# Subtracting the position array inside the score accumulation: minus the identity on TensorE, a five-pass top-k on VectorE

## The chip, the cores and the metric

The kernel runs on 1 core of one Trainium2 chip. It is written engine by engine: each engine has its own list of instructions, and semaphores order them. The metric is the time of one execution in device microseconds (us). PE is TensorE, PEld its weight loads, DVE is VectorE, ACT is ScalarE, POOL is GpSimd, SP is SyncE, which here only starts transfers.

## What is computed

Four layers run one after the other on 16 images of 48 channels and 56 x 56 points. L0 is a graph layer: every point looks for its nine nearest of 784 pooled nodes, where a fixed array `rel_pos` (3136 x 784) is part of the distance. L1 is a 1x1, depthwise 3x3, 1x1 block with 288 hidden channels. L2 is a nearest-neighbour layer within 8 x 8 windows. L3 is a block with a depthwise 3x3 and a gate over the whole image. All is float32. The part that the change is about is this one of L0:

```python
inner = jnp.einsum('bcn,bcm->bnm', xn, yn)
dist = x_sq - 2.0 * inner + y_sq + rel_pos
_, nn_idx = jax.lax.top_k(-dist, K)                          # K = 9
x_j = jax.vmap(lambda feat, idx: feat[:, idx])(yf, nn_idx)
msg = jnp.max(x_j - xf[:, :, :, None], axis=-1)
```

## The kernel before

The layers are pipelined over the images. A round (`rounds`, L380) works on four images at once: L0 of image b, the head of L0 ("H": features, norms, unit vectors) of image b + 1, L1 and L2 of image b - 1 and L3 of image b - 2. There are 19 rounds. The first computes only a head, 13 in the middle are alike and hold every layer, and those at the ends leave layers out. L0 runs in 16 of them, 15 of which hold L1 as well. Each round ends with a barrier: four engines report on `arrived`, SP clears the semaphores and opens `go` (L461 to L464).

Within a round each engine runs its steps in a fixed order written out by hand as a string in `ORDER` (L149): a letter is one step of a stream, a number before it repeats it. S is a score tile on PE, K one pass of the top-k on DVE (on SP: the place where a position tile may be loaded), G the maximum over gathered nodes, M the message product, T the tail of L0 and unit vectors, a, b and p are L1's expansion, depthwise and projection, H the head, N, B, I, O, E, X, Y and Z are L2, and e, f, h, g, r and s are L3. An engine that waits holds up everything behind it in its string.

The top-k of L0 works on 25 tiles of 128 points (the last has 64). For tile t:
- SP loads 128 rows of `rel_pos` into one of two tiles `rel_tile` (`position`, L431). The load of tile t + 2 waits for the first pass of tile t (L438).
- PE multiplies 97 rows of unit vectors and norms into two PSUM banks `ps_scores`, 512 and 272 columns (`l0_scores`, L552). Each of these float32 products appears in the trace as two MATMUL instructions, each with its weight load, so a tile has four. There is one pair of banks: tile t waits for pass 1 of tile t - 1 (L556).
- DVE makes six passes (`l0_topk`, L1077). Pass 1 subtracts the position tile from the banks and writes `scores` in SBUF (L1087). The five others read that: MAX8 (L1091), FIND_INDEX8 (L1094), MATCH_REPLACE8 (L1097), MAX8 (L1100), FIND_INDEX8 (L1103).
- POOL gathers the nine nodes, nine indirect transfers per tile (L492); up to six tiles are in flight. DVE takes the maximum (L1110), PE turns it over by a product with the identity (`l0_message`, L567), ACT stores it, and a strip's tail follows when its tiles are stored.

Other lines that are named below: L627 is L1's depthwise convolution as six accumulating products with diagonal weights, L526 sums squares by a product one column wide, L653 is L2's first product with 48 rows, L707 is L2's gather by one-hot products, L721 is L3's expansion, L1173 and L1184 are L2's own top-8 passes over 64 columns, the first out of a PSUM bank and the second out of SBUF.

Of the kernel before, what the change touches and what calls it, by code (L numbers as in the profile page):

```python
# [11 lines left out]
ALU = mybir.AluOpType  # L12
# [5 lines left out]
POOLED = N // 4  # L18
# [3 lines left out]
LOWEST = -3.0e38  # L22
# [18 lines left out]
TOP_STEPS = 6  # L41
# [70 lines left out]
def steps_of_item(kind, i):  # L112
# [38 lines left out]
        "A73KH42K3I12K6I6K12I6H17K"),  # L151
    "PE": (
        "eSaebeSaebeaSebeMaSbabMaSbabMaSbabMpSaTbaMTbSa2g2TbgaMSrbrTaSMrTSpbrMaSbraSrbMraSbMHaSHbHaMSp2Hb2HMa"
        "S2Hb2Hp2HMSN2HNHMSN2TH2NTBNMSTBSN2TB2NTNTN2T3B2NTEBMSTEBNE2TETETEM3B2TEMNTBSEYTEB2NM2E2TNET3BENMTE2N"
        "SB2TYBETENTE3BE2TETEMNMTE2NSBEYBN2T3E3BTETM2E2TBEBTENTY3BE2T2EM2ETEBTB3ETYEMETET2E2TEYTET3EYTN2Bg"),
    "ACT": (
        "eaebeaebea9febeMa9hba9fbMababM9ha9fbabMpaT9fbaM9hTba2g2TbgMasbTsMasTpbMasbsasbMasbMHab2HaMp2Hb2HaM2H"
        "b2Hp2HM2HNHNHM2TNTNHNTBNTBMN2T2NTN3T2NT4BTBEMNT2E2TETE3TEMNT4BEBTMEYNTEMNENE2TENTEMNT4B2TENBNTYETET2"
        "E2TENMTMENT4BE2TNBNEYT3ETETM2E4B2TBENTNETY2TE2TENEM2E4B2TBE2T2ETEYEMETET2E2TEYTET3EYzT3Bg"),
    "DVE": (  # L160
        "ce6K8fKhKhKhKhfhKhGKhfKfhfKfhKfKfhfKhfKGhfKhfKfhKfKhfKhfKfGhKfKhfKhfKfhKfhKfGKfhfKhfKhfKfhKfKhGKhKqK"
        "3TKg6KG2K3gKs5KsG2Ks2K4T3KqKGKs6Ks2KGs5Ks4KG3KH6KGKH4KqKHKGH3KH2KGKHqH2KGK2NH4KNT3KGK3N3K3TKNK5BGK3N"
        "4K4TNKT4OGO2KXKO3T3BXBXB2XO3NG4TKXT2KN2OX3OXZGO4B3TXB2XO3NXKGKNKXK2O4T2OXKTK3BZBXBX3TX3OXG3NXKGK3ONX"
        "KO4TKXKOK3BZ2BXT2XOGO2X3TKXK3OK3N5BXKOKXZKO4TNGKOKXOTXOXOTXOXO5BTOXOGXTZO4X4O3TOXO2XO2XZX4T3XZN6e"),
# [31 lines left out]
def program(nc, x, rel, weights, vectors, out):  # L196
    ytab = nc.dram_tensor("pooled_nodes", (POOLED, C), F32, kind="Internal").ap()
    wtab = nc.dram_tensor("window_index_table", (2, WINDOWS, WIN, K), BF16, kind="Internal").ap()
    with ExitStack() as ctx:
# [15 lines left out]
        ident = sb("identity", [128, 128])  # L215
        ones = sb("ones", [128, 1])
# [194 lines left out]
        def _(sp):  # L411
# [23 lines left out]
            def topk(i):  # L435
                t, j = divmod(i, TOP_STEPS)
                if j == 0 and t + REL_SLOTS < TILES:
                    sp.wait_ge(S["topk"], i + 1)  # L438
                    position(t + REL_SLOTS)
# [71 lines left out]
        def _(pe):  # L511
# [40 lines left out]
            def l0_scores(t):  # L552

                tw = tile_width(t)
                if t >= 1:
                    pe.wait_ge(S["topk"], TOP_STEPS * (t - 1) + 1)  # L556
                for a, z in ((0, 512), (512, POOLED)):
                    last = pe.matmul(psS[0:tw, a:z], xaug[:, tokens(t)], yaug[:, a:z], start=True, stop=True)  # L558
                last.then_inc(S["scored"], 1)
# [414 lines left out]
        def _(dve):  # L974
            def setup():
# [40 lines left out]

                dve.tensor_copy(lane[:, :], lane_i[:, :])
# [59 lines left out]
            def l0_topk(i):  # L1077
# [4 lines left out]
                if j == 0:  # L1082
                    dve.wait_ge(S["scored"], t + 1)
                    dve.wait_ge(S[f"rel_landed{t % REL_SLOTS}"], 16 * (t // REL_SLOTS + 1))
                    if t >= 1:
                        dve.wait_ge(S["topk"], i)
                    dve.tensor_tensor(sc, psS[0:tw, 0:POOLED], relt[t % REL_SLOTS][0:tw, :], ALU.subtract).then_inc(  # L1087
                        S["topk"], 1)
                elif j == 1:
                    dve.wait_ge(S["topk"], i)  # L1090
                    dve.max(bt[:, 0:8], sc).then_inc(S["topk"], 1)  # L1091
                elif j == 2:
                    dve.wait_ge(S["topk"], i)
                    dve.max_index(ix[:, 0:8], bt[:, 0:8], sc).then_inc(S["topk"], 1)  # L1094
                elif j == 3:
                    dve.wait_ge(S["topk"], i)
                    dve.match_replace(sc, bt[:, 0:8], sc, LOWEST).then_inc(S["topk"], 1)  # L1097
                elif j == 4:
                    dve.wait_ge(S["topk"], i)
                    dve.max(bt[:, 8:16], sc).then_inc(S["topk"], 1)  # L1100
                else:
                    dve.wait_ge(S["topk"], i)
                    dve.max_index(ix[:, 8:16], bt[:, 8:16], sc).then_inc(S["topk"], 1)  # L1103
# [272 lines left out]
```

## Time and profile before

| | |
|---|---|
| median of the runs | 6464.51 us (6459.47 to 6469.55, 2 runs) |
| the profiled execution | 6459.89 us, span 6458.1 us |
| mean granted clock of TensorE | 0.905 of full |
| PE busy | 5690.1 us, 88% of the span |
| PEld busy | 2848.3 us, 44% |
| DVE busy | 5291.2 us, 82% |
| ACT busy | 3602.0 us, 56% |
| POOL busy | 3581.7 us, 55% |

The span runs from the first to the last instruction of the profiled execution. "Busy" is the time in which an engine ran at least one instruction; matmuls overlap, and the ends of single ones are modelled, so their starts are the safer reading. The granted clock is the share of TensorE's full clock (2.4 GHz) in a stretch; it has two levels, 1.0 and 0.5, and a mean between them stands for a mixture.

### The profile page before, as it was taken

What the parts mean: (1) busy time and instruction counts of PE and PEld (TensorE: products, weight loads), DVE (VectorE), ACT (ScalarE), POOL (GpSimd) and SP (SyncE); (2) the same over time, 40 slices, a digit from 0 to 9 for tenths busy, and PEclk for the clock granted to TensorE, in tenths of its full rate; (3) what the DMA queues carried; (4) which work ended last, traced back from release to release, by engine and by line L of the source; (5) the groups of instructions that cost most, each with busy time, mean ns of one, the idle gap of its engine ahead of it and who ended that gap; (6) DMA issues with size and microseconds to landing.
All of it is one profiled execution on the core that took longest, in us unless ns stands there. A gap on an engine that the chain in (4) does not pass through costs nothing.

```text
span 6458.1 us, 75847 instructions
## 1 busy us (share of the span) xinstructions
PE 5690.1 (88%) x22144; PEld 2848.3 (44%) x22144; DVE 5291.2 (82%) x11999; ACT 3602.0 (56%) x6567; POOL 3581.7 (55%) x3625
## 2 busy tenths in 40 slices
PE   3569999898999989899998989899898989999885
PEld 2224545454444545444454544445454544544342
DVE  4647998888898888889888888898888889898626
ACT  1122756657474655747465564747556474755545
POOL 0757656474756647374665747476574747656100
PEclk9659899989999898999989999999989899898887
DMA  1212222232223223222322322222232222222000
GB/s 27 63 37 63 49 65 56 48 72 45 67 45 69 51 49 70 44 67 44 71 52 51 66 47 67 51 65 51 54 66 45 67 49 66 49 58 59 14 14 17
DMA packets 266210, 340.97 MB, mean 53 GB/s; under 512 B 136480, under 2 KB 199584, under 8 KB 264096
## 3 DMA queue, kind: packets, MB, share of 16 engines
q1 hardware_dynamic: 143392, 239.06, 13.7%
q0 software_dynamic: 115200, 86.93, 9.6%
q10 hardware_dynamic: 7168, 9.64, 0.6%
q8 instruction: 202, 3.31, 0.2%
q14 instruction: 248, 2.03, 0.1%
HBM read 322.39 MB, written 12.95 MB: 52 GB/s over the span
## 4 chain that ended last, share of the span: by engine, by line
POOL 32%; PE 27%; issue 19%; DVE 12%; ACT 6%; DMA 4%; DVEq 0%; SPq 0%; POOLq 0%; ACTq 0%
POOL gathered_nodes L492 32%; PE ps_bank L627 7%; PE ps_bank L707 4%; PE ps_scores L558 3%; DMA gathered_nodes<-pooled_nodes,neighbours 3%; ACT l_hidden_padded L926 2%; PE ps_bank L721 2%; DVE l_tap_sums L1240 2%; PE ps_bank L526 1%; PE ps_bank L518 1%; PE ps_bank L640 1%; DVE neighbours L1103 1%; DVE layer_space L1212 1%; PE ps_l L600 1%; DVE best_scores L1100 1%
## 5 line engine op out<-in xcount | busy, mean ns | idle before, releaser
L492 POOL DMA_INDIRECT gathered_nodes<-pooled_nodes,neighbours x3600 | 3533.7, 982 | 1898.1 <-issue 1040.8
L627 PE MATMUL ps_bank<-l_hidden_padded,l_tap_diagonals 128*128 128x392 f32 (+1 forms) x3840 | 1428.0, 522 | 81.0 <-ACT l_hidden_padded L833 80.5
L707 PE MATMUL ps_bank<-one_hot,layer_space 128*96 128x288 f32 x3136 | 968.6, 433 | 119.1 <-ACT edge_space L905 57.1
L627 PEld LDWEIGHTS ps_bank<-l_hidden_padded,l_tap_diagonals 128*128 128x128 f32 x3840 | 724.4, 194 | 762.5 <-ACT l_hidden_padded L833 221.4
L843 ACT ACTIVATE layer_space<-ps_bank,bn_shift,bn_scale 128x392 f32<-128x392 f32 (+1 forms) x320 | 220.5, 689 | 1030.6 <-PE ps_bank L627 1030.6
L558 PE MATMUL ps_scores<-y_unit_augmented,x_unit_augmented 97*128 97x512 f32 (+3 forms) x1600 | 732.5, 587 | 15.7 <-DVE scores L1087 13.0
L707 PEld LDWEIGHTS ps_bank<-one_hot,layer_space 128*96 128x96 f32 x3136 | 462.8, 167 | 587.2 <-issue 323.0
L1240 DVE SCALAR_TENSOR_TENSOR l_tap_sums<-l_hidden_padded,l_taps,l_tap_sums 128x448 f32<-128x448 f32 x896 | 580.5, 676 | 4.9
L1087 DVE TENSOR_TENSOR scores<-ps_scores,rel_tile 128x784 f32<-128x784 f32 (+1 forms) x400 | 388.2, 970 | 151.7 <-PE ps_scores L558 126.5
L558 PEld LDWEIGHTS ps_scores<-y_unit_augmented,x_unit_augmented 97*128 97x128 f32 (+1 forms) x1600 | 323.3, 215 | 411.5 <-issue 311.8
L905 ACT ACTIVATE layer_space<-ps_bank,l_shift,packed_vectors 96x288 f32<-96x288 f32 x800 | 426.9, 582 | 105.3 <-PE ps_bank L707 53.5
L1110 DVE TENSOR_REDUCE gathered_max<-gathered_nodes 128x48 f32<-128x432 f32 (+1 forms) x400 | 351.2, 878 | 161.1 <-DMA gathered_nodes<-pooled_nodes,neighbours 158.7
L905 ACT ACTIVATE edge_space<-ps_bank,l_shift,packed_vectors 96x288 f32<-96x288 f32 x768 | 412.0, 583 | 107.7 <-PE ps_bank L707 97.6
L1203 DVE TENSOR_SCALAR one_hot<-x_image,lane 64x576 f32<-64x576 bf16 x784 | 387.0, 523 | 46.9 <-PE ps_bank L707 18.3
L1091 DVE MAX8 best_scores<-scores 128x8 f32<-128x784 f32 (+1 forms) x400 | 389.0, 972 | 7.6
L1100 DVE MAX8 best_scores<-scores 128x8 f32<-128x784 f32 (+1 forms) x400 | 388.4, 971 | 5.8
L1103 DVE FIND_INDEX8 neighbours<-best_scores,scores 128x8 uint32<-128x784 f32 (+1 forms) x400 | 387.1, 968 | 0.2
L1094 DVE FIND_INDEX8 neighbours<-best_scores,scores 128x8 uint32<-128x784 f32 (+1 forms) x400 | 386.7, 967 | 0.2
L1097 DVE MATCH_REPLACE8 scores<-best_scores,scores 128x784 f32<-128x784 f32 (+1 forms) x400 | 383.3, 958 | 0.9
L926 ACT ACTIVATE l_hidden_padded<-ps_bank,bn_shift,bn_scale 32x448 f32<-32x448 f32 (+1 forms) x448 | 319.0, 712 | 65.0 <-PE ps_bank L721 50.5
L484 POOL COPY features_and_messages<-l_hidden 48x3136 f32<-48x3136 f32 x16 | 47.0, 2938 | 544.3 <-SPq L463 544.3
L613 PE MATMUL ps_bank<-edge_space,packed_weights 112*128 112x392 f32 x640 | 294.0, 542 | 4.7 <-DVE edge_space L1127 3.9
(178 smaller groups left out, 8722.2 us busy)
## 6 DMA issues: line engine op xcount, KB each, us to landing
rel_tile<-rel_dram SPq DMA_DIRECT2D x384, 392.0 KB
gathered_nodes<-pooled_nodes,neighbours POOLq DMA_INDIRECT x3600
x_image<-window_index_table SPq DMA_DIRECT2D x112, 288.0 KB
x_image<-window_index_table SPq DMA_DIRECT2D x112, 216.0 KB
l_hidden<-x_dram SPq DMA_DIRECT2D x16, 588.0 KB, 6.3
x_image<-x_dram SPq DMA_DIRECT2D x16, 588.0 KB, 6.4
out_dram<-out_strip ACTq DMA_DIRECT2D x112, 84.0 KB, 2.0
rel_tile<-rel_dram SPq DMA_DIRECT2D x16, 196.0 KB
```

The source lines that it names most:

```text
L492: pool.indirect_dma_start(gath[t % FLIGHT][0:tile_width(t), k, :], None, ytab, bass.IndirectOffsetOnAxis(idx[0:tile_width(t), t, k:k + 1], ...
L558: last = pe.matmul(psS[0:tw, a:z], xaug[:, tokens(t)], yaug[:, a:z], start=True, stop=True)
L627: last = pe.matmul(bk[2 + i % 2][:, 0:(z - a) * SIDE], diag1[:, c, m, dx, :], hp[:, c, m:m + z - a, dx:dx + SIDE], start=(m == 0 and dx == ...
L707: pe.matmul(edge_bank(q)[0:2 * C, 0:HALF * K], ba[s % 2][:, u, :], oh[e % 4][:, i * HALF:(i + 1) * HALF, :], start=True, stop=True).then_i ...
L905: act.activation(ge[e % 4][:, i * HALF:(i + 1) * HALF, :].rearrange("p n k -> p (n k)"), edge_bank(q)[0:2 * C, 0:HALF * K], ACT.Gelu, scal ...
L926: act.activation(hp3[p, r0 + dr:r1 + dr, c0 + dc:c1 + dc], src, ACT.Silu, scale=inv[p, BN_E:BN_E + 1], bias=shift[p, BN_E:BN_E + 1]).then_inc(
L1087: dve.tensor_tensor(sc, psS[0:tw, 0:POOLED], relt[t % REL_SLOTS][0:tw, :], ALU.subtract).then_inc(S["topk"], 1)
L1091: dve.max(bt[:, 0:8], sc).then_inc(S["topk"], 1)
L1100: dve.max(bt[:, 8:16], sc).then_inc(S["topk"], 1)
L1103: dve.max_index(ix[:, 8:16], bt[:, 8:16], sc).then_inc(S["topk"], 1)
L1203: dve.tensor_scalar(oh[e % 4][0:WIN, :, :].rearrange("p n k -> p (n k)"), spread[part][:, at * EDGES:(at + 1) * EDGES], lane[64:128, 0:1], ...
L1240: dve.scalar_tensor_tensor(out=acc, in0=src, scalar=tap3[:, k:k + 1], in1=acc, op0=ALU.mult, op1=ALU.add).then_inc(S[f"o_summed{s % 2}"], 1)
```

## The change

- The banks hold scores minus positions when PE is done. After the two score products (now with `stop=False`), `l0_scores` waits for the position tile and adds two products, with minus the identity as weights and the position tile as the moving operand.
- `minus`, the identity times -1, is made once in DVE's setup.
- DVE's subtract is gone: five passes per tile. The first MAX8, FIND_INDEX8 and MATCH_REPLACE8 read the banks, and the replace writes `scores` in SBUF for the last two.
- The banks are therefore free after pass 3 of the tile and not after pass 1; the position tile is free when the scores are done, so SP waits for `scored`.
- The order strings of SP, PE, ACT and DVE are written anew.

```diff
-TOP_STEPS = 6
+TOP_STEPS = 5
...
     "PE": (
-        "eSaebeSaebeaSebeMaSbabMaSbabMaSbabMpSaTbaMTbSa2g2TbgaMSrbrTaSMrTSpbrMaSbraSrbMraSbMHaSHbHaMSp2Hb2HMa"
-        "S2Hb2Hp2HMSN2HNHMSN2TH2NTBNMSTBSN2TB2NTNTN2T3B2NTEBMSTEBNE2TETETEM3B2TEMNTBSEYTEB2NM2E2TNET3BENMTE2N"
-        "SB2TYBETENTE3BE2TETEMNMTE2NSBEYBN2T3E3BTETM2E2TBEBTENTY3BE2T2EM2ETEBTB3ETYEMETET2E2TEYTET3EYTN2Bg"),
+        "eSeaSebeaSebeMaebMaSbaSbMabaSbMaTbaSbpMSaMTba2g2TbaMgSbraTrbrMTraSbprMaSrbraSbMHaSbM2HaSb2HMaSpb2HMa"
+        "Sb2Hp2HMSN2HNMS2HNHS2T2NHTNBMSTNBM2TB2NSTN3BTNBM2TSTBE2NTENE2TETETE3BN2TMETEBYTBEMS2N2TENTETE3BNME2T"
+        "ESBEYBT2NETNE3B2TETEMNSTE2NE2TEBYEBTENTME3B2E2TMETBYTNBE2TE3BET2ETEMETEBYEBTET3E2TETYT7EYTN2Bg"),
...
+        minus = sb("minus_identity", [128, 128])
...
             def topk(i):
                 t, j = divmod(i, TOP_STEPS)
                 if j == 0 and t + REL_SLOTS < TILES:
-                    sp.wait_ge(S["topk"], i + 1)
+                    sp.wait_ge(S["scored"], t + 1)
                     position(t + REL_SLOTS)
...
                 if t >= 1:
-                    pe.wait_ge(S["topk"], TOP_STEPS * (t - 1) + 1)
+                    pe.wait_ge(S["topk"], TOP_STEPS * (t - 1) + 3)
                 for a, z in ((0, 512), (512, POOLED)):
-                    last = pe.matmul(psS[0:tw, a:z], xaug[:, tokens(t)], yaug[:, a:z], start=True, stop=True)
+                    pe.matmul(psS[0:tw, a:z], xaug[:, tokens(t)], yaug[:, a:z], start=True, stop=False)
+                pe.wait_ge(S[f"rel_landed{t % REL_SLOTS}"], 16 * (t // REL_SLOTS + 1))
+                for a, z in ((0, 512), (512, POOLED)):
+                    last = pe.matmul(psS[0:tw, a:z], minus[0:tw, 0:tw], relt[t % REL_SLOTS][0:tw, a:z], start=False,
+                                     stop=True)
                 last.then_inc(S["scored"], 1)
...
+                done(dve.tensor_scalar(minus[:, :], ident[:, :], -1.0, None, ALU.mult))
...
                 if j == 0:
                     dve.wait_ge(S["scored"], t + 1)
-                    dve.wait_ge(S[f"rel_landed{t % REL_SLOTS}"], 16 * (t // REL_SLOTS + 1))
                     if t >= 1:
                         dve.wait_ge(S["topk"], i)
-                    dve.tensor_tensor(sc, psS[0:tw, 0:POOLED], relt[t % REL_SLOTS][0:tw, :], ALU.subtract).then_inc(
-                        S["topk"], 1)
+                    dve.max(bt[:, 0:8], psS[0:tw, 0:POOLED]).then_inc(S["topk"], 1)
                 elif j == 1:
                     dve.wait_ge(S["topk"], i)
-                    dve.max(bt[:, 0:8], sc).then_inc(S["topk"], 1)
+                    dve.max_index(ix[:, 0:8], bt[:, 0:8], psS[0:tw, 0:POOLED]).then_inc(S["topk"], 1)
                 elif j == 2:
                     dve.wait_ge(S["topk"], i)
-                    dve.max_index(ix[:, 0:8], bt[:, 0:8], sc).then_inc(S["topk"], 1)
+                    dve.match_replace(sc, bt[:, 0:8], psS[0:tw, 0:POOLED], LOWEST).then_inc(S["topk"], 1)
                 elif j == 3:
-                    dve.wait_ge(S["topk"], i)
-                    dve.match_replace(sc, bt[:, 0:8], sc, LOWEST).then_inc(S["topk"], 1)
-                elif j == 4:
                     dve.wait_ge(S["topk"], i)
                     dve.max(bt[:, 8:16], sc).then_inc(S["topk"], 1)
                 else:
```

## Rows read from the trace of the kernel before

**Rows 1.** The profile page, part 1: busy us, share of span, instructions.

```profile
PE 5690.1 (88%) x22144; PEld 2848.3 (44%) x22144; DVE 5291.2 (82%) x11999; ACT 3602.0 (56%) x6567; POOL 3581.7 (55%) x3625
```

**Rows 2.** Windows by round: length; busy PE, PEld, DVE, ACT, POOL; PEclk; DMA; GB/s.

```profile
141.00:471.00 330.00, 192.55 (x402) 76.33 (x402) 187.79 (x289) 55.26 (x109) 216.81 (x226) 0.63 0.23 51
471.00:829.00 358.00, 331.19 (x1352) 170.83 (x1352) 289.01 (x664) 185.45 (x352) 220.95 (x226) 0.93 0.26 58
829.00:5683.00 4854.00, 4504.20 (x17993) 2272.40 (x17993) 4240.23 (x9608) 2934.27 (x5344) 2916.76 (x2939) 0.93 0.26 57
5683.00:6050.00 367.00, 332.91 (x1216) 160.84 (x1216) 319.69 (x714) 207.15 (x365) 226.25 (x226) 0.90 0.25 56
```

**Rows 3.** Windows by stage of one round, columns as in rows 2.

```profile
2698.00:2848.00 150.00, 139.30 (x383) 66.79 (x384) 135.52 (x218) 74.02 (x129) 98.90 (x98) 0.94 0.32 73
2848.00:2976.00 128.00, 127.01 (x582) 66.98 (x581) 104.25 (x266) 79.88 (x147) 93.80 (x98) 0.87 0.28 58
2976.00:3064.00 88.00, 78.30 (x415) 40.14 (x414) 83.39 (x254) 68.99 (x132) 30.61 (x32) 0.98 0.16 33
```

**Rows 4.** Timeline of PE at the round's start: start, us, work, [idle before <-releaser].

```profile
2701.37 1.83 PE L721 MATMUL ps_bank<-x_current_and_done,packed_weights 48*128 48x448 f32 x2 [5.40 <-issue]
```

**Rows 5.** Chain that ended last, within 2860 to 2880: start, us, work.

```profile
2866.61 4.71 PE ps_bank L627 x12
...
2874.28 1.32 PE ps_scores L558 x4
```

**Rows 6.** Windows, score products L558 alone: length; busy PE, PEld; then as above.

```profile
2698.00:2848.00 150.00, 22.92 (x57) 11.17 (x58) 0.94 0.32 73
2848.00:2976.00 128.00, 20.16 (x40) 8.04 (x38) 0.87 0.28 58
2976.00:3064.00 88.00, 1.53 (x4) 0.47 (x4) 0.98 0.16 33
...
829.00:5683.00 4854.00, 570.17 (x1300) 254.61 (x1300) 0.93 0.26 57
```

**Rows 7.** Windows, the subtract L1087 alone: length; busy DVE; then as above.

```profile
2698.00:2848.00 150.00, 13.60 (x14) 0.94 0.32 73
2848.00:2976.00 128.00, 8.74 (x9) 0.87 0.28 58
2976.00:3064.00 88.00, 1.93 (x2) 0.98 0.16 33
```

**Rows 8.** Line L558 in 829 to 5683: its idle and its waiters (us, times).

```profile
  DVE scores L1087: 19.6, 28
...
  DVE scores L1087: 97.1, 87
```

**Rows 9.** Timeline of PE in stage B.

```profile
2873.00 0.42 PE L567 MATMUL ps_messages<-identity,gathered_max 128*48 128x128 f32 x2
...
2892.17 1.73 PE L526 MATMUL ps_bank<-ones,squares 48*112 48x1 f32 x16
...
2911.03 2.98 PE L558 MATMUL ps_scores<-y_unit_augmented,x_unit_augmented 97*128 97x512 f32 x4
...
2918.22 1.73 PE L653 MATMUL ps_bank<-x_current_and_done,packed_weights 48*48 48x448 f32 x2
```

**Rows 10.** Windows, a stretch of stage B, columns as in rows 2.

```profile
2896.00:2932.00 36.00, 36.00 (x166) 19.96 (x165) 29.14 (x78) 23.77 (x43) 27.17 (x30) 0.62 0.31 68
```

**Rows 11.** Groups of DVE passes: shapes, count | busy us, mean ns | idle.

```profile
L1091 DVE MAX8 best_scores<-scores 128x8 f32<-128x784 f32 x384 | 373.6, 973 | 7.6
L1087 DVE TENSOR_TENSOR scores<-ps_scores,rel_tile 128x784 f32<-128x784 f32 x384 | 372.7, 971 | 151.1 <-PE ps_scores L558 126.5 <-DMA rel_tile<-rel_dram 7.2
...
L1173 DVE MAX8 window_best<-ps_bank 128x8 f32<-128x64 f32 x336 | 54.3, 216 | 25.2 <-PE ps_bank L695 25.2
...
L1184 DVE MAX8 window_best<-window_without_best 128x8 f32<-128x64 f32 x336 | 51.9, 205 | 0.0
```

**Rows 12.** Timeline of DVE, first tile of a round.

```profile
2706.15 0.97 DVE L1087 TENSOR_TENSOR scores<-ps_scores,rel_tile 128x784 f32<-128x784 f32 x1 [2.39 <-PE ps_scores L558]
```

More of the change, by code:

```diff
@@ L150 @@
     "SP": (
-        "A73KH42K3I12K6I6K12I6H17K"),
+        "A51KH50K3I5K3I5K15I6H14K"),
     "PE": (
-        "eSaebeSaebeaSebeMaSbabMaSbabMaSbabMpSaTbaMTbSa2g2TbgaMSrbrTaSMrTSpbrMaSbraSrbMraSbMHaSHbHaMSp2Hb2HMa"
-        "S2Hb2Hp2HMSN2HNHMSN2TH2NTBNMSTBSN2TB2NTNTN2T3B2NTEBMSTEBNE2TETETEM3B2TEMNTBSEYTEB2NM2E2TNET3BENMTE2N"
-        "SB2TYBETENTE3BE2TETEMNMTE2NSBEYBN2T3E3BTETM2E2TBEBTENTY3BE2T2EM2ETEBTB3ETYEMETET2E2TEYTET3EYTN2Bg"),
+        "eSeaSebeaSebeMaebMaSbaSbMabaSbMaTbaSbpMSaMTba2g2TbaMgSbraTrbrMTraSbprMaSrbraSbMHaSbM2HaSb2HMaSpb2HMa"
+        "Sb2Hp2HMSN2HNMS2HNHS2T2NHTNBMSTNBM2TB2NSTN3BTNBM2TSTBE2NTENE2TETETE3BN2TMETEBYTBEMS2N2TENTETE3BNME2T"
+        "ESBEYBT2NETNE3B2TETEMNSTE2NE2TEBYEBTENTME3B2E2TMETBYTNBE2TE3BET2ETEMETEBYEBTET3E2TETYT7EYTN2Bg"),
     "ACT": (
-        "eaebeaebea9febeMa9hba9fbMababM9ha9fbabMpaT9fbaM9hTba2g2TbgMasbTsMasTpbMasbsasbMasbMHab2HaMp2Hb2HaM2H"
-        "b2Hp2HM2HNHNHM2TNTNHNTBNTBMN2T2NTN3T2NT4BTBEMNT2E2TETE3TEMNT4BEBTMEYNTEMNENE2TENTEMNT4B2TENBNTYETET2"
-        "E2TENMTMENT4BE2TNBNEYT3ETETM2E4B2TBENTNETY2TE2TENEM2E4B2TBE2T2ETEYEMETET2E2TEYTET3EYzT3Bg"),
+        "2eae9fbeaebeaM9he9fbMaba9h9fbMababMa9fT9hbabpMaMTba2g2TbaMgbasTsbMsTasbpMa2sbsabMHabM2Hab2HaMpb2HaMb"
+        "2Hp2HMN2HM2HNH2NH3TNHTBNMTNBMN2TNTN4B3TNTBNMTENT2E2TETEN3TETE4BTEBYTMNENMN2TETENTE2TMEN4BETNBEYTNETE"
+        "2TENMTE2NTE2TE4BTEBYENTETM3E2TME4BTNYB3TNENE2TETETETEMTE4BTEBYETET3E2TETYT7EYzT3Bg"),
     "DVE": (
[L161 to L164, printed above, removed]
+        "ce4KfK5fKfKfKhfhKhK2hfGhfhfhfKfhfKfKhfhKGfhKfhfhfhfhfKfKfKhKfKhfGKhfKfhfKhfKhfKfhfGKhfKhfKhKhKgG5KqG"
+        "3K3T2KG3g5KsG2s4Ts2KG3KqsKs4KsG5KHKG4KH2KG3KH4KGqKH2KG3KHqHG4KH2N4KNHG3KT3K3NKG2K3TN2K5BK3NKG2K4TNT2"
+        "K3O4BXB3TOXOX2OGX3NKXKO4T2ONTXOXGOKXZ3B3TBXBOGOKX3NKX2K4TKOX2OXTONKX2KX3BZ2BX3TOXOGO3NKX2K2OGXN2K4TO"
+        "XKXT2OXKZ5BXOXG3TO3X3NKXK4OZN4T5BOXOTXOXTXGXT4O2XOTXZO5BOX3T5XOZ4O4TOXO6XZN6e"),
 }
```

## The prediction

> **What bounds the kernel now.** I read the busy shares first. They name two candidates, PE and DVE, and leave ACT and POOL far behind [rows 1]. Cut by round, the 13 alike rounds take 4854 us, 373.4 each, and in each PE is busy 4504.20 / 13 = 346.5 us and DVE 326.2 [rows 2]. A barrier ends every round, so each round's length is set inside it. I therefore cut one round, 2698 to 3070 us, where the work changes character [rows 3]:
> - A, to 2848: L1, the end of L3, 14 tiles' scores. PE busy 139.30 of 150, DVE 135.52. Of PE's 10.70 us of idle, 5.40 is the restart behind the barrier [rows 4].
> - B, to 2976: the end of L1, the next image's features, the start of L2, 10 tiles' scores. PE 127.01 of 128, DVE 104.25. PE alone ends last.
> - C, to 3064: L2 gathers and tails, one tile's scores. DVE 83.39 of 88, PE 78.30. DVE ends last.
>
> Is "busy" on PE real work? The chain inside B says so: every piece of it is PE's, one behind the other without a gap; twelve depthwise matmuls take 4.71 us there, a tile's four score instructions 1.32 us [rows 5]. Now the same cut for the score line alone: 22.92 us in A, 20.16 in B, 1.53 in C [rows 6]. The subtraction stands beside it: 13.60, 8.74 and 1.93 us [rows 7]. So the scores sit where PE ends last or nearly so.
>
> A rule from the Trainium skill is a rival here (*Perfetto Trace Analysis*, Identifying the Most-Contended Engine): matmul busy time misjudges PE, and the share of weight loads should be read instead. That share is 44% [rows 1], so by the page DVE, at 82%, would be the engine to relieve. The dense chain of B disagrees with that reading; the rival stands below with its own price.
>
> **What the change removes.** One pass per tile, 24.26 us of DVE a round [rows 7]. In A and B this frees an engine that is not last: DVE already spent 97.1 us of the 13 rounds waiting for PE's scores [rows 8]. Only C's two passes, 1.93 us, leave the path.
>
> **What it adds on PE.** Four more instructions per tile, over the same 784 columns, float32 like the old ones, with 128 rows in place of 97. The nearest price is the score line itself: 570.17 us for 325 tiles in the alike rounds [rows 6], 1.754 us a tile, 43.9 us a round. Bounds: 1.32 us at the full granted clock [rows 5] and 2.98 where the clock is at its lower level, 1.2 GHz [rows 9], so 33 to 74 us a round. I take the mean, because the new instructions stand directly behind the old ones and so meet the same clock. The identity as weights gives no discount: the message product, also against an identity, takes 0.42 us for two instructions of 128 columns [rows 9], 3.3 ns a column against the scores' 1.7.
>
> Stage by stage: A, 22.92 less the 5.30 us of PE idle that is not the restart, 17.6. B, 20.16 less 0.99, 19.2. C, one tile in 9.7 us of idle, nothing, and 1.93 off DVE. Together 34.9; the 13-round mean is 0.7 below this round's score time, so 34.1.
>
> **The clock.** In B it fell to a mean of 0.62 over 2896 to 2932, with PE busy all 36 us [rows 10]. Before it fell, PE ran products one column wide and 48 rows deep, and 48-row products went on in it [rows 9]. Twice the 128-column score work there may bring the full level back sooner. Bounds: nothing, and 36 x 0.38 = 13.7 us a round. I take 2, near nothing, since the narrow products all stay and the three score groups already in the stretch did not lift it. That leaves 32 us.
>
> **The other edits.** Three passes now read the banks instead of one. MAX8 over 64 columns takes 216 ns from a bank and 205 from SBUF; at 784 columns the subtract, reading a bank, took 971 and MAX8 from SBUF 973 [rows 11]. So 0 to 11 ns for each bank read more (index and replace priced like MAX8): at most 0.5 us a round for the two, in stages where DVE waits anyway; uncovered, 9 us in all. The Trainium skill speaks against it (*VectorE: DVE Perf Modes*, The TRN2 errata): 62 more cycles per instruction from PSUM, an estimate of 65 ns, 3.2 us a round. The rows bear out a sixth of that, and while PE is last the sum is the same by either.
>
> The PE wait for the banks moves from pass 1 to pass 3, about 2 us later per tile. Behind it on PE stand L1's depthwise groups and their ACT evictions. Before, DVE had five passes and its other work to cover the refill; now two passes, 2 us, and other work. In A and B PE needs longer than DVE for a tile, so DVE is ready first: nothing; uncovered, see the second rival. The new PE wait for the position tile meets loads two tiles ahead; only a round's first tile is close. There the subtraction at 2706.15 waited 2.39 us for PE's scores, not for the load [rows 12], so the load had landed within the time that PE's first two products take: nothing; if it landed last, below the 2.98 us of those products. SP's wait moves to the scores' end; behind it are later position tiles and the window-index transfers, and it now opens no later after the scores than before: nothing. The orders are re-laid, but of 25 scores 22 now stand ahead of the first L2 gather where 21 did, and 28 gathers behind the last became 30, so the load stays in A and B. The extra setup pass is under 1 us. POOL is busy 2916.76 / 13 = 224 of 373 us a round [rows 2], and a longer round only gives it slack.
>
> **Sum.** 13 alike rounds x 32 = 416. Round 471 to 829 has 26.8 us of PE idle, like them: 32. Round 5683 to 6050 has 34.1, 7 more: 25 [rows 2]. Round 141 to 471 has PE busy 192.55 of 330, so it holds 25 tiles even at 2.98 us, 75 in all; 2 for its first tile, which nothing covers, 2.98 less the pass of 0.97. Together 475, on 6459.9 us (span 6458.1): 6935 us. The runs' median is 6464.5, 0.07% above.
>
> **Rivals.**
> 1. *Packed* (0.13). The new order lets PE lose all idle but the restart: 346.5 + 33 to 43.9 + 5.4 = 385 to 396, middle 390, +17 a round: 6459.9 + 15 x 17 = 6715. For: DVE, freer, answers sooner. Against: C keeps 9.7 us of PE idle behind DVE and ACT.
> 2. *Banks held too long* (0.08). PE stands at each score for the replace. Before, it stood 19.6 us in 28 waits for the subtract [rows 8], 0.7 each; 25 such waits add 17.5: 49.5 x 15, 7200. For: two passes of cover. Against: PE's longer turn.
> 3. *Clock stays up* (0.12). The scores cost 33 and B's dip gives back 13.7: 33 - 5.3 - 1 - 1.9 - 13.7 = 11, 6459.9 + 165 = 6625. Against: the three score groups already in the dip. The Trainium skill (*TensorE: Matmul & The Clock Gate*, Part 1: The HAM clock gate) lets activity release the throttle, which is this direction; the dip, with PE busy throughout, does not bear it out so simply.
> 4. *Faster* (0.04). DVE, 326.2 us a round and last in C, sets the end throughout, and a round loses its 24.3: 6459.9 - 15 x 24.3 = 6095. The page on traces above, of the Trainium skill, points here. It needs PE to take the new work into its 26.9 us of idle a round, so under 1.08 us a tile; the cheapest row is 1.32.
>
> **How the numbers follow.** The forecast has 0.63, with its own range 6760 to 7130 (20 to 45 us a round). To hold 8 in 10 the range reaches down past the packed case and up short of the held banks: 6690 to 7130. About 2% (129 us) can be told from no change. Within it lies half of rival 3, 0.06; faster, rival 4, 0.04; slower the rest, 0.90.
>
> **What would show it.** Score line: 3200 matmuls and about 1460 us. PE's busy time near 6400 us, DVE's near 4900. Alike rounds of about 405 us, with A and B longer by 17 and 18 and C unchanged. DVE's waits for scores, now at its first MAX8, well above 97 us. The first MAX8 within 15 ns of 973. Rival 1 shows as PE idle under 12 us a round, rival 2 as PE idle at the score line on the replace, rival 3 as a mean clock above 0.97, rival 4 as rounds near 349. I would be wrong if the added pair took far less than the scores, or if the clock moved.

## The result and the profile after

| | before | after |
|---|---|---|
| median of the runs | 6464.51 us | 6756.45 us (6744.21 to 6768.69, 2 runs) |
| ratio | 1 | 1.0447 [1.0408, 1.0486] |
| profiled execution | 6459.89 us, span 6458.1 | 6768.69 us, span 6766.6 |
| mean granted clock of TensorE | 0.905 | 0.921 |

The change makes the kernel 4.5% slower. Two parts of the page of the kernel after, the busy shares and some of the costliest groups (us busy, mean ns of one; then the idle time before them and what ended it):

```profile
PE 6142.3 (91%) x23744; PEld 3119.9 (46%) x23744; DVE 4938.8 (73%) x11600; ACT 3591.0 (53%) x6567; POOL 3571.0 (53%) x3625
...
L559 PE MATMUL ps_scores<-y_unit_augmented,x_unit_augmented 97*128 97x512 f32 (+3 forms) x1600 | 733.1, 588 | 52.6 <-DVE scores L1098 49.8
L1092 DVE MAX8 best_scores<-ps_scores 128x8 f32<-128x784 f32 (+1 forms) x400 | 391.3, 978 | 489.9 <-PE ps_scores L562 485.4
...
L562 PE MATMUL ps_scores<-rel_tile,minus_identity 128*128 128x512 f32 (+3 forms) x1600 | 690.6, 559 | 4.5 <-DMA rel_tile<-rel_dram 4.5
...
L1101 DVE MAX8 best_scores<-scores 128x8 f32<-128x784 f32 (+1 forms) x400 | 388.8, 972 | 8.5
L1095 DVE FIND_INDEX8 neighbours<-best_scores,ps_scores 128x8 uint32<-128x784 f32 (+1 forms) x400 | 389.0, 973 | 0.2
L1104 DVE FIND_INDEX8 neighbours<-best_scores,scores 128x8 uint32<-128x784 f32 (+1 forms) x400 | 386.8, 967 | 0.0
L1098 DVE MATCH_REPLACE8 scores<-best_scores,ps_scores 128x784 f32<-128x784 f32 (+1 forms) x400 | 385.0, 963 | 0.0
```

DVE gave up 352 us (82 to 73% of a longer span), PE took on 452 [rows 1]. The first MAX8 now waits 485 us for the new products (L562), while PE stands 49.8 us at its scores (L559) for DVE. The windows by round of after, columns as in [rows 2], and below them the third window once more for the four score products of a tile alone:

```profile
141.00:484.00 343.00, 231.73 (x502) 100.33 (x502) 164.04 (x264) 55.09 (x109) 216.45 (x226) 0.63 0.20 49
484.00:863.00 379.00, 360.32 (x1452) 188.56 (x1452) 266.41 (x638) 184.62 (x352) 220.32 (x226) 0.94 0.23 54
863.00:5984.00 5121.00, 4865.18 (x19292) 2488.48 (x19292) 3956.99 (x9282) 2925.10 (x5343) 2909.35 (x2938) 0.95 0.23 54
5984.00:6362.00 378.00, 351.09 (x1316) 173.19 (x1316) 296.60 (x688) 205.60 (x364) 223.93 (x226) 0.95 0.23 54
...
863.00:5984.00 5121.00, 1060.33 (x2600) 0.95 0.23 54
```

The 13 alike rounds take 5121 us, 393.9 each, where they took 373.4: +20.5. The other three rounds with L0 grew by 13, 21 and 11 us. 13 x 20.5 and these make 312, against 308.5 in the span. An alike round splits as follows (before from [rows 2, 6]):

| us a round | before | after | difference |
|---|---|---|---|
| PE busy with the score group | 43.9 | 81.6 | +37.7 |
| PE busy with all else | 302.6 | 292.7 | -9.9 |
| PE idle | 26.9 | 19.7 | -7.2 |
| round | 373.4 | 393.9 | +20.5 |

The second line is the one to look at: nothing there was changed, yet it shrank, while the mean granted clock rose from 0.93 to 0.95. The depthwise line, 128 rows deep, kept its time (1154.3 us before, 1155.7 after, 13 rounds). Of the lines with fewer rows many lost, and so did L2's gather products, though 128 rows deep (779.4 to 759.6 us). Here are four PE groups of the alike rounds, before and then after (busy us, mean ns, idle):

```profile
L595 PE MATMUL ps_l<-score_map,packed_weights 48*96 48x448 f32 x364 | 198.8, 629 | 2.8 <-ACT ffn_hidden L820 2.4 <-DVE score_map L1119 0.2
L600 PE MATMUL ps_l<-ffn_hidden,packed_weights 96*48 96x448 f32 x364 | 174.8, 607 | 31.6 <-ACT ffn_hidden L820 31.6
L665 PE MATMUL ps_bank<-identity,window_norm_columns 112*65 112x112 f32 x728 | 114.9, 316 | 4.1 <-ACT window_norm_columns L876 2.5
L653 PE MATMUL ps_bank<-x_current_and_done,packed_weights 48*48 48x448 f32 x182 | 96.0, 611 | 0.0
```

```profile
L600 PE MATMUL ps_l<-score_map,packed_weights 48*96 48x448 f32 x364 | 179.9, 574 | 0.3
L605 PE MATMUL ps_l<-ffn_hidden,packed_weights 96*48 96x448 f32 x364 | 165.7, 581 | 0.0
L670 PE MATMUL ps_bank<-identity,window_norm_columns 112*65 112x112 f32 x728 | 97.4, 282 | 3.9 <-ACT window_norm_columns L881 3.9
L658 PE MATMUL ps_bank<-x_current_and_done,packed_weights 48*48 48x448 f32 x182 | 86.4, 555 | 0.0
```

The trace also records when the granted clock stood at which level. Laid over PE's busy time, it gives 48.9 us an alike round at the lower level before and 40.1 after; outside the score group 37.1 and 19.1. Count busy time at the lower level by half, and the lines outside the group take 284.1 and 283.1 us: 9.0 of the 9.9 us are the clock. Counted so, the score group grew from 38.0 to 71.1, by 33.1 us, 1.32 a tile.

Where in the round did the 20 us go? Three first starts cut a round in both traces. First two lines of before (which are not among its rows above), then three of after; each gives the durations in ns (least, median, most) and the first and last start:

```profile
L518 PE MATMUL ps_bank<-l_hidden,packed_weights x14: 536/554/573, 2846.0 to 2889.0; 48*48 48x448 f32 x14
L707 PE MATMUL ps_bank<-one_hot,layer_space x196: 403/406/795, 2932.1 to 3065.5; 128*96 128x288 f32 x196
```

```profile
L726 PE MATMUL ps_bank<-x_current_and_done,packed_weights x14: 536/640/1107, 2840.7 to 2876.6; 48*128 48x448 f32 x14
L519 PE MATMUL ps_bank<-l_hidden,packed_weights x14: 535/555/574, 2994.1 to 3049.4; 48*48 48x448 f32 x14
L712 PE MATMUL ps_bank<-one_hot,layer_space x196: 403/407/484, 3100.9 to 3228.9; 128*96 128x288 f32 x196
```

From the first L3 product (2701.4 before, [rows 4]) to the first head product: 144.6 before, 153.4 after, +8.8. From there to the first L2 gather: 86.1 and 106.8, +20.7. The gathers themselves: 133.4 and 128.0, -5.4. (This round grew by more than the mean of 20.5.) The new strings moved work between the stretches, so these are not prices of stages: 14 tiles' scores stood in the first stretch before and 12 do after, 7 and 10 in the second, and 12 depthwise products moved along. The loss is ahead of the gathers, and the second stretch has no idle of PE in either kernel (busy 86.10 of 86.10 us and 106.80 of 106.80). Some pieces of the chain of after, within 2980 to 3040 (start, us, work):

```profile
2986.68 1.32 PE ps_scores L559 x4
2988.00 1.32 PE ps_scores L562 x4
2989.32 4.51 PE ps_bank L632 x12
```

The new products stand behind the scores in the chain and take the same 1.32 us.

### The profile page after: what moved, and what is told of

It is laid out like the page before. It is cut to its first block, busy times and chain, and to the rows that moved or that the text cites. A ratio compares the mean times of both kernels' runs of the same rounds, so it can differ in the third digit from the quotient of the medians.

```text
span 6766.6 us, 78632 instructions
## 1 busy us (share of the span) xinstructions
PE 6142.3 (91%) x23744; PEld 3119.9 (46%) x23744; DVE 4938.8 (73%) x11600; ACT 3591.0 (53%) x6567; POOL 3571.0 (53%) x3625
## 4 chain that ended last, share of the span: by engine, by line
PE 67%; POOL 10%; DVE 8%; ACT 7%; issue 7%; DMA 2%; DVEq 0%; SPq 0%; POOLq 0%; ACTq 0%
PE ps_bank L632 14%; PE ps_bank L712 10%; POOL gathered_nodes L493 10%; PE ps_scores L559 7%; PE ps_scores L562 7%; PE ps_bank L645 3%; PE ps_l L600 2%; DVE l_tap_sums L1241 2%; PE ps_bank L618 2%; PE ps_bank L690 2%; PE ps_l L605 2%; PE ps_bank L527 2%; PE ps_l L541 2%; PE ps_bank L663 2%; PE ps_bank L658 1%
## 5 line engine op out<-in xcount | busy, mean ns | idle before, releaser
L712 PE MATMUL ps_bank<-one_hot,layer_space 128*96 128x288 f32 x3136 | 949.7, 426 | 71.6 <-ACT layer_space L910 31.4
L559 PE MATMUL ps_scores<-y_unit_augmented,x_unit_augmented 97*128 97x512 f32 (+3 forms) x1600 | 733.1, 588 | 52.6 <-DVE scores L1098 49.8
L1092 DVE MAX8 best_scores<-ps_scores 128x8 f32<-128x784 f32 (+1 forms) x400 | 391.3, 978 | 489.9 <-PE ps_scores L562 485.4
L712 PEld LDWEIGHTS ps_bank<-one_hot,layer_space 128*96 128x96 f32 x3136 | 452.5, 164 | 531.0 <-issue 321.4
L562 PE MATMUL ps_scores<-rel_tile,minus_identity 128*128 128x512 f32 (+3 forms) x1600 | 690.6, 559 | 4.5 <-DMA rel_tile<-rel_dram 4.5
L559 PEld LDWEIGHTS ps_scores<-y_unit_augmented,x_unit_augmented 97*128 97x128 f32 (+1 forms) x1600 | 323.9, 215 | 423.5 <-issue 285.5
L562 PEld LDWEIGHTS ps_scores<-rel_tile,minus_identity 128*128 128x128 f32 (+1 forms) x1600 | 345.9, 217 | 295.8 <-issue 245.1
L1204 DVE TENSOR_SCALAR one_hot<-x_image,lane 64x576 f32<-64x576 bf16 x784 | 388.4, 523 | 50.6 <-DMA x_image<-window_index_table 23.3
L1101 DVE MAX8 best_scores<-scores 128x8 f32<-128x784 f32 (+1 forms) x400 | 388.8, 972 | 8.5
L1095 DVE FIND_INDEX8 neighbours<-best_scores,ps_scores 128x8 uint32<-128x784 f32 (+1 forms) x400 | 389.0, 973 | 0.2
L1104 DVE FIND_INDEX8 neighbours<-best_scores,scores 128x8 uint32<-128x784 f32 (+1 forms) x400 | 386.8, 967 | 0.0
L1098 DVE MATCH_REPLACE8 scores<-best_scores,ps_scores 128x784 f32<-128x784 f32 (+1 forms) x400 | 385.0, 963 | 0.0
```

The source lines that it names most:

```text
L562: last = pe.matmul(psS[0:tw, a:z], minus[0:tw, 0:tw], relt[t % REL_SLOTS][0:tw, a:z], start=False, stop=True)
L712: pe.matmul(edge_bank(q)[0:2 * C, 0:HALF * K], ba[s % 2][:, u, :], oh[e % 4][:, i * HALF:(i + 1) * HALF, :], start=True, stop=True).then_i ...
L1092: dve.max(bt[:, 0:8], psS[0:tw, 0:POOLED]).then_inc(S["topk"], 1)
L1095: dve.max_index(ix[:, 0:8], bt[:, 0:8], psS[0:tw, 0:POOLED]).then_inc(S["topk"], 1)
L1204: dve.tensor_scalar(oh[e % 4][0:WIN, :, :].rearrange("p n k -> p (n k)"), spread[part][:, at * EDGES:(at + 1) * EDGES], lane[64:128, 0:1], ...
```

## The experiments

Each kernel was timed against the kernel before on the same chip. The "round" is the mean of the 13 alike rounds in the profile, with PE's share of it; the clock is the mean granted one in the same window, and the last column is PE's busy time at its lower level. A round is read from one profile, and the kernel before itself ran 6497, 6470 and 6469 us in the three groups of runs, so differences of some 2 us a round say nothing. Line numbers are each kernel's own.

| kernel | ratio [95%] | round | PE busy | PE idle | clock | PE busy at 1.2 GHz |
|---|---|---|---|---|---|---|
| before | 1 | 373.4 | 346.5 | 26.9 | 0.93 | 48.9 |
| after | 1.0447 [1.0408, 1.0486] | 393.9 | 374.2 | 19.7 | 0.95 | 40.1 |
| scores_twice | 1.0446 [1.0391, 1.0502] | 395.7 | 372.4 | 23.3 | 0.95 | 35.2 |
| scores_twice_48 | 1.0903 [1.0868, 1.0938] | 411.5 | 389.4 | 22.1 | 0.92 | 61.3 |
| five_no_products | 1.052 [1.0486, 1.0553] | 397.2 | 361.6 | 35.6 | 0.89 | 80.8 |
| new_order_six | 1.107 [1.1033, 1.1108] | 420.9 | 376.9 | 44.0 | 0.85 | 115.0 |
| hold_16 | 1.0445 [1.041, 1.0479] | 396.9 | 362.6 | 34.3 | 0.89 | 82.2 |
| old_order_16 | 1.0668 [1.0633, 1.0702] | 404.7 | 373.5 | 31.3 | 0.92 | 60.8 |
| tall_before | 0.997 [0.9952, 0.9988] | 373.6 | 342.0 | 31.5 | 0.93 | 45.7 |
| tall_after | 1.0394 [1.0368, 1.042] | 390.8 | 367.0 | 23.8 | 0.95 | 31.2 |
| new_order_six_twice | 1.139 [1.1322, 1.1458] | 435.6 | 400.8 | 34.8 | 0.88 | 96.8 |
| five_gathers_no_products | 1.0027 [1.0, 1.0055] | 380.9 | 356.8 | 24.0 | 0.90 | 72.4 |
| five_gathers_before | 0.9838 [0.9777, 0.9899] | 370.5 | 346.4 | 24.1 | 0.93 | 50.0 |

PE busy less half of the last column is 322.0 us before, and 319.2 to 321.4 in the six other kernels that issue the same number of products. So where PE's busy time differs among these seven, it is nearly all the clock.

### The columns alone: scores_twice and scores_twice_48

The kernel before, its order strings and its six passes; the score pair is made twice, the second over the first. In the second kernel the extra pair reads only 48 of the 97 rows.

```diff
+                for a, z in ((0, 512), (512, POOLED)):
+                    pe.matmul(psS[0:tw, a:z], xaug[0:97, tokens(t)], yaug[0:97, a:z], start=True, stop=True)
                 for a, z in ((0, 512), (512, POOLED)):
                     last = pe.matmul(psS[0:tw, a:z], xaug[:, tokens(t)], yaug[:, a:z], start=True, stop=True)
```

> The kernel before, old order and six passes, with each tile's two score products made twice (the second pair starts the banks afresh, so the first pair is overwritten). It adds to PE the same 784 columns a tile as the change, and nothing else: no longer hold of the banks, no position wait on PE, no pass off DVE. Theory 1 (PE's columns are the cost): PE busy up by 37.7 us a round, as in the change's union, less about 6 of idle and 6 to 10 of clock, +22 to +26 a round, 6790 to 6850 us. Theory 2 (the longer hold of the banks and the new waits are the cost): near the kernel before, 6460 to 6560 us.

> As scores_twice, but the extra pair reads only the first 48 rows of its operands (its result is overwritten). The columns are the same. If the clock's gain in the changed kernel (0.905 to 0.921) came from the added products being tall (128 rows, or 97 here), this run keeps the clock at 0.905 or lower and is slower than scores_twice by 6 to 10 us a round, 90 to 150 us in all. If row count does not matter to the clock, the two are within 30 us of each other with the same clock.

Windows of the alike rounds, scores_twice and then scores_twice_48; in each, all engines and then the score group alone:

```profile
854.00:5998.00 5144.00, 4840.74 (x19292) 2478.79 (x19292) 4239.45 (x9607) 2932.36 (x5343) 2910.20 (x2938) 0.95 0.25 54
...
854.00:5998.00 5144.00, 1033.05 (x2600) 0.95 0.25 54
```

```profile
899.00:6249.00 5350.00, 5062.09 (x19294) 2516.46 (x19296) 4247.96 (x9608) 2936.24 (x5344) 2905.54 (x2939) 0.92 0.24 52
...
899.00:6249.00 5350.00, 1151.35 (x2601) 0.92 0.24 52
```

With DVE's work as it was (4239.45 us against 4240.23), the columns alone cost 22.3 us a round, as theory 1 expected (22 to 26), and the ratio is that of the whole change, 1.0446 against 1.0447. So in the old strings PE's columns are enough for the whole loss. The equal ratio alone does not prove it for the changed kernel, since the hold alone reaches the same one (hold_16 below); what speaks there is that PE waits for the replace only 1.4 us a round.

The two kernels issue the same columns and differ in the rows of the extra pair. The 48-row one is 15.8 us a round longer at a lower mean clock, more than the 6 to 10 that were expected. Of the 17.0 us of PE busy time between the two kernels, 9.1 is in the score group (1033.05 to 1151.35) and 7.9 in lines that are the same in both. Those lines ran at the lower level for 37.5 us a round with the 48-row pair and 18.3 with the 97-row one, against 37.1 before. So what the added products give back through the clock depends here on what they are, not on their columns alone.

### The change without its products: five_no_products and new_order_six

The first is the changed kernel with only the score pair on PE; the positions are left out of its distances. All else stays: the new strings, five passes that read the banks, the long hold, the wait for the position tile (it now stands between the pair's two products). The second has the new strings too, but the old six passes: DVE subtracts, and the banks are free after that. SP's wait for the next position load is back at the subtract, too. The edit of the first, against the changed kernel:

```diff
-                for a, z in ((0, 512), (512, POOLED)):
-                    pe.matmul(psS[0:tw, a:z], xaug[:, tokens(t)], yaug[:, a:z], start=True, stop=False)
+                pe.matmul(psS[0:tw, 0:512], xaug[:, tokens(t)], yaug[:, 0:512], start=True, stop=True)
                 pe.wait_ge(S[f"rel_landed{t % REL_SLOTS}"], 16 * (t // REL_SLOTS + 1))
-                for a, z in ((0, 512), (512, POOLED)):
-                    last = pe.matmul(psS[0:tw, a:z], minus[0:tw, 0:tw], relt[t % REL_SLOTS][0:tw, a:z], start=False,
-                                     stop=True)
+                last = pe.matmul(psS[0:tw, 512:POOLED], xaug[:, tokens(t)], yaug[:, 512:POOLED], start=True, stop=True)
```

> The changed kernel without the two products with minus the identity: the positions are left out of the scores. New order, five passes, banks held to the replace, PE still waits for the position tile. Theory 1: PE is back at its old load, so the rounds go back to 366 to 373 us (stage C shorter by two passes), 6380 to 6465 us. Theory 2 (hold and waits): little of the loss goes away, 6650 us or more.

> The new order strings with the old arithmetic: DVE subtracts (two instructions, subtract and first MAX8, at the place of the new first pass), no products with minus the identity, banks free after the subtract. It shows the new order alone. Theory 1: near the kernel before, 6440 to 6520 us, since the scores stand where they stood. Rival: the new strings themselves cost some 20 us a round, 6700 us or more; or they gain over 10 a round, under 6310 us, which would mean that the products cost more than the change shows.

In both, theory 1 missed by far, and the time lies on the rival's side: 6827 and 7180 us. Windows of five_no_products, and two of its waits in the alike rounds (us in total, times, longest us), then the windows of new_order_six:

```profile
860.00:6023.00 5163.00, 4700.74 (x17992) 2366.57 (x17992) 3959.59 (x9282) 2930.66 (x5343) 2912.68 (x2938) 0.89 0.25 53
...
DVE gathered_max L1108 <- DMA gathered_nodes<-pooled_nodes,neighbours: 408.3, 150, 6.3
...
PE ps_scores L558 <- DVE scores L1095: 70.3, 39, 3.0
```

```profile
893.00:6365.00 5472.00, 4899.39 (x17993) 2466.51 (x17994) 4266.39 (x9608) 2934.50 (x5344) 2884.10 (x2939) 0.85 0.24 50
```

Taking the products out of the changed kernel does not take the loss out: 397.2 us a round against 393.9 with them. In the new strings without the products, DVE comes to the gathers' maximum before they have landed (408.3 us, 31 a round), PE comes to the banks before the replace, and PE stalls 8.7 us a round more than before. The same PE work then takes 15.1 us a round more, at a clock of 0.89. In new_order_six PE stalls still more and the clock is lower, though no bank is held long in it; but there SP's string, too, meets a wait that it was not written for (see new_order_six_twice below). So the new strings by themselves are no free re-laying: they go with the passes, waits and products of the change.

### The hold alone, and the change in the old strings: hold_16 and old_order_16

hold_16 is the kernel before, in which the scores of tiles 1 to 16 wait for pass 4 (the replace) of the tile ahead and not for pass 1; in the change the replace is pass 3, so this hold is a pass longer. old_order_16 makes the change for tiles 0 to 15, in the old strings. The old strings with the hold or the products on every tile were not run.

```diff
-                    pe.wait_ge(S["topk"], TOP_STEPS * (t - 1) + 1)
+                    pe.wait_ge(S["topk"], TOP_STEPS * (t - 1) + (4 if t <= 16 else 1))
```

> The kernel before, where PE's score of tiles 1 to 16 waits for the replace (pass 4) of the tile ahead and not for its subtract: the hold of the banks alone, with no added product and no pass taken off. Theory 1: DVE is ready before PE comes to the next score, so nothing, ratio within 0.5% of 1. Rival (hold): 16 waits of 0.7 us or more, +11 a round, ratio 1.025 or more.

> The change for tiles 0 to 15 only, with the old order strings (the old first pass is empty for these tiles); tiles 16 to 24 subtract on DVE as before. Theory 1 (the added columns are the cost, the strings matter little): 16/25 of scores_twice's 22 us a round, +14 a round, ratio 1.03 (1.02 to 1.04). Rival (the longer hold of the banks stalls PE where the order was not written for it): +25 a round or more, ratio over 1.055.

Waits of PE for the replace within the alike rounds: hold_16 (its windows first), old_order_16, and last the same wait in the kernel after:

```profile
822.00:5981.00 5159.00, 4713.28 (x17992) 2370.94 (x17992) 4242.99 (x9607) 2934.79 (x5343) 2913.53 (x2938) 0.89 0.24 54
...
PE ps_scores L558 <- DVE scores L1097: 141.7, 78, 4.4
```

```profile
PE ps_scores L567 <- DVE scores L1120: 125.5, 78, 2.9
```

```profile
PE ps_scores L559 <- DVE scores L1098: 18.8, 24, 1.4
```

In both the rival of the expectation came true. The hold alone costs 23.5 us a round, as much as the columns alone, with no instruction added. PE stands 141.7 / 13 = 10.9 us a round at the replace; idle time as a whole rises by 7.4. The other 16.1 us are PE's unchanged work taking longer, at a clock of 0.89 for 0.93: PE is busy at the lower level for 82.2 us a round in place of 48.9, and the clock fell 6.2 times a round in place of 4.2. The Trainium skill tells of the like in another kernel (*TensorE: Matmul & The Clock Gate*, A second HAM failure mode: psum-queue depth-cycling): PE idles briefly and often between groups of products while it cycles through PSUM banks, and the clock goes back and forth. These counts agree in direction.

In the changed kernel this wait is 18.8 / 13 = 1.4 us a round. With the old strings and the change on 16 tiles it is 9.7 us a round, and the round 404.7. The new strings earn their place by hiding the hold.

### Taller products elsewhere: tall_before and tall_after

If the height of the products sets the clock, padding the operands of other narrow products with rows of zeros should give time back. Four buffers of L0 (the squares, the score map, the hidden ones of the graph block and of the feed-forward block) are padded to 128 zeroed rows, in the kernel before and in the changed one.

```diff
-        sq = [sb(f"squares{i}", [C, SW]) for i in range(2)]
+        sq = [sb(f"squares{i}", [128, SW]) for i in range(2)]
...
-        smap = sb("score_map", [C, SW])
+        smap = sb("score_map", [128, SW])
...
```

> The kernel before with four narrow operands made 128 rows tall: the squares (48 rows, line 526), the score map (48, line 595), the graph hidden and the FFN hidden (96, lines 587 and 600). The added rows are zero, so results and columns stay as they are. Theory (the clock answers to how tall the products are, as scores_twice against scores_twice_48 says): the granted clock rises from 0.905 to 0.92 or more, alike rounds shorten by 5 to 11 us, 1 to 2.5% faster. Rival (it answers to something else, such as columns streamed): same clock, within 0.5% of the kernel before.

> The changed kernel with the same four operands made 128 rows tall. Theory: it has less half-clock time left to win back (0.95 in its alike rounds against 0.93), so 3 to 8 us a round, ratio to the kernel before 1.025 to 1.04. Rival: unchanged, 1.045.

Windows of tall_before, whose first column after the length is PE's busy time:

```profile
836.55:5692.81 4856.26, 4446.44 (x17992) 2281.39 (x17992) 4240.85 (x9608) 2927.76 (x5344) 2923.88 (x2939) 0.93 0.26 57
```

The expected 1 to 2.5% did not come: 0.3% on the kernel before, and 1.0394 against 1.0447 on the changed one, whose intervals overlap. In tall_before PE is busy 4.5 us a round less, of which the clock has 1.6 (45.7 us at the lower level in place of 48.9). The round is the same: the time turned into idle, 26.9 to 31.5 us. So height moved the clock little in these lines, and what it freed is not on the path; why it counts so much more in scores_twice_48 stays open. No kernel here that computes what the one before does beats it by more than that 0.3%.

### What the new strings wait for: six passes again, and fewer gathers

new_order_six_twice is new_order_six with the score pair made twice: the changed kernel's strings and PE work, but with the subtract and without the long hold. five_gathers_no_products is five_no_products with five gathers per tile (four neighbours left out, and the positions), five_gathers_before the kernel before with five, as its control.

```diff
-                    for k in range(K):
+                    for k in range(5):
...
```

> new_order_six with each tile's score products made twice (the first pair is overwritten): the new strings, PE's load as in the changed kernel, six passes on DVE, banks free after the subtract. new_order_six took 420.9 us a round. Theory 1 (in the new strings PE's load sets the pace and keeps the clock up, and DVE takes a sixth pass in the 28 us a round that it waits for scores in the changed kernel): 394 to 402 us a round, ratio 1.045 to 1.065, although it does more than new_order_six. Rival (the pass taken off DVE is what keeps the change at 4.5%): 415 us or more, ratio over 1.10. If the hold of the banks still costs in the changed kernel, it would show here as a round under 390.

> five_no_products (positions left out) with five of the nine gathers per tile and a maximum over five (four neighbours left out). In five_no_products DVE stood 31 us a round for gathered nodes and PE's clock was 0.89. Theory A (the new strings without the products run into POOL's gather pace, and PE's stalls then cost clock): the waits for gathers vanish, rounds fall from 397 by 10 us or more beyond what five_gathers_before gains. Theory B (the hold and the strings cost, not the gathers): 390 us or more.

> The control: the kernel before with five of nine gathers per tile (four neighbours left out). DVE stood only 3.9 us a round for gathered nodes there, and PE is last, so 0 to 4 us a round, ratio 0.99 to 1.00, by both theories.

Windows of new_order_six_twice and of five_gathers_no_products; for the first also DVE's wait for L2's window indices, there and in the kernel after, for the second also PE's wait for the replace:

```profile
907.00:6570.00 5663.00, 5211.13 (x19293) 2651.24 (x19293) 4271.99 (x9608) 2938.55 (x5344) 2884.18 (x2939) 0.88 0.23 49
...
DVE one_hot L1224 <- DMA x_image<-window_index_table: 157.7, 45, 6.7
```

```profile
DVE one_hot L1204 <- DMA x_image<-window_index_table: 10.3, 17, 1.1
```

```profile
777.00:5728.00 4951.00, 4638.61 (x17992) 2339.87 (x17992) 3845.94 (x9282) 2925.06 (x5343) 1644.69 (x1638) 0.90 0.22 49
...
PE ps_scores L558 <- DVE scores L1095: 20.9, 14, 2.3
```

With the subtract back on DVE, the new strings take 435.6 us a round for 393.9, far beyond theory 1 and on the side of the rival. So the parts of the change that are undone here are worth 41.7 us in these strings. They are the pass taken off DVE and SP's wait; that the banks are also free earlier did not make up for them. With SP's wait back at the subtract, the window-index transfers stand behind later position loads in SP's string, and DVE waits 12.1 us a round for them, 0.8 in the kernel after. How the 41.7 us split was not tested.

Fewer gathers take 16.3 us off five_no_products, and DVE's 31 us of waits for them are gone; they take 2.9 off the control's round. The other 13.4 of the 23.8 by which five_no_products is longer than before thus go with the gathers, as theory A expected. Most likely that is their pace, but the edit also takes 8.7 us a round off DVE's maximum (8.2 in the control), which this does not separate. PE's wait for the replace falls with them (70.3 to 20.9 us). About 10 us a round stay (380.9 against 370.5), with PE's idle the same (24.0 and 24.1): they are work at the lower clock level, 72.4 us against 50.0. How they split between the hold and the strings was not separated. The control as a whole gained 1.6%, more than the 1% expected; 48 of some 107 us lie in the first round with L0 (282 us for 330).

The single costs do not add: columns 22.3, hold of 16 tiles 23.5, strings without the products 23.8, all together 20.5 us a round. In the old strings the products cost the loss; in the new ones taking them out brings nothing back, since other waits and a lower clock then set the round. Whether another order would make the added columns cheaper was not tested.

## Why the prediction was right or wrong

**Direction and bound: right.** Four more instructions per tile on PE cost time, though DVE lost a pass; scores_twice shows it in the old strings without the change's other parts. The forecast's split by stage, 17.6 us in A and 19.2 in B, can't be read off the cut above, since tiles moved from the first stretch to the second. Ahead of the gathers the round grew by 8.8 and 20.7 us, in the gathers not at all.

**The size: too high.** Forecast were 32 us a round and 6935 us; measured were 20.5 and 6756. That is inside the range, but just below the forecast's own 6760 to 7130, in the room left for the packed case (+17, 6715). It is not that case by its own sign: PE's idle is 19.7 us a round and not under 12. By terms, from the table of the first section:

- *The score line as the price of its twin*, 43.9 us a round: 37.7 measured. The two groups add up to 572.7 + 542.3 us in the alike rounds, 2.0 a round less than twice the old line. The remaining 4.2 is their overlap in the trace: 1060.33 us is what both cover together. The row chosen counts one group's tail, which the next group covers, and the group's own time at the lower clock level. At the full clock the pair costs 33.1, the forecast's lower bound. That the identity as weights gives no discount came out so (1.32 us for the new four instructions as for the old), though the message product, from which it was read, has the identity as the moving operand (L567).
- *The clock, a give-back of 2*: the term that failed most. The unchanged lines lost 9.9 us a round, 9.0 of it by the clock. The step reasoned that the narrow products all stay, and that three score groups in the dip had not lifted the clock. scores_twice against scores_twice_48 shows that the deeper extra pair does lift it: 15.8 us a round between them. The mechanism of rival 3 was therefore at work, in part: the mean clock rose to 0.95, and not above 0.97. That the clock moved is one of the two signs that the forecast named for being wrong.
- *PE idle taken up*, 9.8 us by the stage terms (DVE's 1.93 in C among them): 7.2 measured.

With these, 32 - 6.2 - 7.9 + 2.6 = 20.5.

**The hold of the banks, priced at nothing: right for the changed kernel, by a reason that does not carry it.** The step said that PE needs longer than DVE for a tile, so that DVE is ready first. In the old strings it is not: hold_16 has 10.9 us a round of waits, and old_order_16, where PE has the added products on 16 tiles, still 9.7. hold_16 costs 23.5 in all, above the 17.5 named for the uncovered case, since that counted the stall and not the slower work behind it. In the new strings the wait is 1.4 us, and 5.4 without the products (1.6 with fewer gathers besides). So the re-laid strings hide most of the hold; what PE's longer turn adds to that is not separated from the gathers.

**The orders, "the load stays": wrong as a step.** It counted scores ahead of the gathers and missed that the strings set which engine is early where. five_no_products and new_order_six cost 5.2 and 10.7% with no column added, the second with SP's wait moved back as well. This does not show in the total, since strings, relief and columns came together.

**Relief of DVE, 1.93 us: not shown.** In the new strings, undoing it together with SP's wait costs 41.7 us a round; net of strings and hold, the change differs from its columns alone by -1.8 us. That this is near -1.93 is a sum of large terms, and no support for the step.

**Bank reads, 0 to 11 ns each: right.** MAX8 takes 978 ns from the banks and 972 from SBUF, the index search 973 and 967, the replace 963 and, in the kernel before, 958. The Trainium skill's table (*VectorE: DVE Perf Modes*, The TRN2 errata), from which the estimate of 65 ns was worked out, is not borne out by these passes.

**The other signs.** DVE's wait at the first MAX8 rose to 361.1 us in the alike rounds (97.1 before, [rows 8]), as forecast. DVE's busy time, 4938.8, is near the 4900 forecast; PE's, 6142.3, is well under the 6400, for the two reasons above. The score lines have 3200 matmuls and 1424 us (1460 forecast). The position wait cost 4.5 us in all (L562). The first round with L0 grew by 13 us where 2 were forecast. PE stood 22.5 us there for the replace, 12.7 for the subtract before; whether that is the cause was not tested.

**Faster** (0.04) needed DVE as the bound throughout. Here DVE lost 352 us of work and the kernel became 292 us longer, and scores_twice, with DVE's work unchanged, 4.5% longer as well. The rule of *Perfetto Trace Analysis* in the Trainium skill (Identifying the Most-Contended Engine) pointed the other way, by the low share of weight loads. The measurement decides.

## What to carry to other kernels

Before work is moved off an engine, cut the trace into stages and ask which engine ends each; moving work to PE, at 127 of 128 us in a stage, costs time even where the other engine gains: here 20.5 us a round for 33.1 of added work at the full clock, as idle time (7.2) and the clock (4.4, the added work's own slow time counted) gave some back. To price a stall of PE, add what the granted clock takes behind it: in hold_16 two thirds of its cost was in PE's busy time, where no wait shows it. An order written by hand belongs to the durations it was written for, so an experiment that changes one duration or one wait in it measures the order too; undo each part in both orders before it is called cheap or dear, and see what every engine's string then waits for.

## What was not expected of the hardware

- Stalls at the banks of at most 4.4 us, 78 of them in 13 rounds, went with a granted clock of 0.89 in place of 0.93 and 16.1 us a round of longer PE work (hold_16). Counted at the full clock the work is the same, 321.4 us a round against 322.0.
- The same columns with 48 rows instead of 97 cost 15.8 us a round more, at 0.92 instead of 0.95 (scores_twice_48); yet zero rows added to other narrow products moved the time by 0.3 to 0.5% only.
- MAX8, the index search and the replace over 784 columns cost 5 to 6 ns more when they read PSUM (978, 973 and 963 ns; from SBUF 972, 967 and, in the kernel before, 958).
